# Feed-forward input transposed by a 32x32-block VectorE operation and sixteen SBUF-to-SBUF DMAs a group, in place of eight TensorE transposes

**Profile.** The page is one execution under the profiler, slowest core; times in us unless marked ns, Lnnn a source line. Parts: engine busy times, 40 slices in busy tenths (PEclk is TensorE's granted clock), DMA queues, the critical chain, the costliest instruction groups (busy, mean ns, idle before and its releaser), DMA issues.

```text
span 980.2 us, 36967 instructions
## 1 busy us (share of the span) xinstructions
PE 893.9 (91%) x14408; PEld 758.8 (77%) x14408; DVE 735.9 (75%) x1824; ACT 568.3 (58%) x1358; POOL 292.7 (30%) x344
## 2 busy tenths in 40 slices
PE   3889889888889888889789999999999999999996
PEld 2777777777777777777667898888888888888885
DVE  5888889989888988889766756666666666666664
ACT  3776777777777777777645556333333333444441
POOL 3464556556556555556450000000000000000000
PEclk9999999999999999999999999999999999999999
DMA  6311111111111111110039991111111111111101
GB/s 174 89 40 33 32 43 32 32 43 32 32 43 32 32 43 32 32 43 21 3 86 231 219 228 33 43 43 43 43 48 59 43 43 43 43 43 43 43 22 43
DMA packets 35335, 56.50 MB, mean 58 GB/s; under 512 B 3684, under 2 KB 28900, under 8 KB 35300
## 3 DMA queue, kind: packets, MB, share of 16 engines
q1 hardware_dynamic: 35300, 56.02, 20.0%
HBM read 39.22 MB, written 8.39 MB: 49 GB/s over the span
## 4 chain that ended last, share of the span: by engine, by line
issue 55%; DVE 26%; PE 14%; DVEq 3%; DMA 1%; POOL 0%; SPq 0%; POOLq 0%; ACT 0%
DVE scores_sb L656 7%; PE psum L818 5%; DVE scratch L581 4%; PE psum L867 4%; DVE q_norm L687 3%; DVE state_sb L596 2%; PE psum L860 2%; DVE stream L643 2%; DVE den L680 2%; PE psum L873 2%; DVE q_norm L678 1%; DVE den_inv L685 1%; DVE den_max L683 1%; DVE scratch L577 1%; DVEq L577 1%
## 5 line engine op out<-in xcount | busy, mean ns | idle before, releaser
L530 ACT ACTIVATE split_store<-psum 128x512 fp32r<-128x512 f32 x128 | 76.8, 600 | 206.2 <-PE psum L818 206.0
L818 PE MATMUL psum<-wqkv_hl,split_store 128*128 128x512 f32 (+1 forms) x768 | 171.0, 359 | 19.4 <-DVE wqkv_hl L563 9.5
L1060 PE MATMUL psum<-w_hl,split_store 128*128 128x512 f32 x512 | 182.8, 401 | 0.0
L818 PE MATMUL psum<-wqkv_hl,w_hl 128*128 128x512 f32 x768 | 181.7, 395 | 0.0
L818 PEld LDWEIGHTS psum<-wqkv_hl,w_hl 128*128 128x128 f32 x768 | 143.2, 188 | 34.1
L818 PEld LDWEIGHTS psum<-wqkv_hl,split_store 128*128 128x128 f32 x768 | 120.1, 193 | 39.0 <-issue 16.6
L373 POOL TENSOR_TENSOR rstd<-var,exponent 128x4 f32<-128x4 f32 x16 | 16.1, 1008 | 444.9 <-DVE var L635 444.9
L1062 PE MATMUL psum<-w_hl,split_store 128*128 128x256 f32 x512 | 143.8, 281 | 0.0
L786 DVE TENSOR_TENSOR split_store<-scratch,split_store 128x512 fp32r<-128x512 f32 x128 | 88.6, 693 | 60.7 <-ACT scratch L534 60.6
L1060 PEld LDWEIGHTS psum<-w_hl,split_store 128*128 128x128 f32 x512 | 96.2, 188 | 23.3
L997 PE MATMUL psum<-split_store 128*128 128x256 f32 (+1 forms) x576 | 93.6, 324 | 4.3 <-DVE split_store L722 2.6
(11 more groups left out here) (99 smaller groups left out, 1652.7 us busy)
## 6 DMA issues: line engine op xcount, KB each, us to landing
slot<-factors SPq DMA_DIRECT2D x64, 320.0 KB, 4.7
xT_in<-xT SPq DMA_DIRECT2D x64, 128.0 KB, 2.0
stream<-x SPq DMA_DIRECT2D x64, 128.0 KB, 2.1
scratch<-stream SPq DMA_DIRECT2D x16, 512.0 KB, 2.9
out<-stream SPq DMA_DIRECT2D x16, 512.0 KB, 2.9
slot<-w_qkv SPq DMA_DIRECT2D x2, 384.0 KB, 4.1
slot<-w_out SPq DMA_DIRECT2D x1, 256.0 KB, 4.8
const_sb<-consts SPq DMA_DIRECT2D x1, 161.0 KB, 4.7
```

What stands on the lines that cost most here:

```text
L530: copy(hT_hl[:, 0, f, :], bank[f % RING], ACT.Gelu_apprx_tanh)
L818: product = mm(to, left[a], right[b], start=start and first and i == 0, stop=(last and i == 2) or not start, skip_group_check=not start)
L1060: mm(to.rearrange("p (a n) -> p a n", a=2), high, w2_hl[:, :, f, :], start=(f == 0), stop=True, skip_group_check=True)
```

**Old kernel.**

- Time, median of 3: 982.92 us (979.42 to 983.47)
- Profiled execution, its own time: 982.45 us
- Its span: 980.2 us
- TensorE busy: 893.9 us, 91%
- VectorE busy: 735.9 us, 75%
- ScalarE busy: 568.3 us, 58%
- GpSimd busy: 292.7 us, 30%
- DMA packets: 35335, 56.50 MB
- 640 to 824 us, feed-forward: TensorE busy: 184.00 of 184.00 us
- the same stretch: VectorE, ScalarE busy: 120.36, 77.42 us
- the same stretch: share of the 16 DMA engines: 0.12
- one ScalarE operation over 128x512 (L530), mean: 600 ns
- one VectorE add over 128x256 (L795), mean: 425 ns

**Task.**

```python
def _L0_ffn_ref(x, fc1_A, fc1_B, fc2_A, fc2_B, fc1_logits, fc2_logits):
    W1 = _compose_weight(fc1_logits, fc1_A, fc1_B)   # top 32 of 64, softmax, sum of A_k @ B_k: 256 x 1024
    W2 = _compose_weight(fc2_logits, fc2_A, fc2_B)   # 1024 x 256
    h = jax.nn.gelu(jnp.einsum('bsd,df->bsf', x, W1))
    return jnp.einsum('bsf,fd->bsd', h, W2)

x = L0_attn_x
x = _layernorm(x + _L0_attn_ref(x, L0_attn_w_qkv, L0_attn_w_out), axis=-1)
x = _layernorm(x + _L0_ffn_ref(x, ...), axis=-1)
```

**Patch.** The input of the feed-forward is transposed by VectorE and DMAs.

TensorE no longer transposes. VectorE turns each 32x32 block of the copied group within its place, in one operation over 128 x 1024 elements. SyncE then issues sixteen DMAs, each for 32 partitions, that put the blocks in their places in what was `v_half`; each moves eight runs of 32 elements (128 bytes) per partition. ScalarE and VectorE split from SBUF instead of PSUM. The turn of group g + 2 stands at the end of group g in VectorE's program, and the sixteen issues at the start of `group_step` in SyncE's. For the first group turn and placing stand inside the second factor product, for the second one ahead of the loop over groups.

```diff
@@ -137,6 +137,10 @@
 
         gelu_out = scratch[:, 0:2]
         x1_group = scratch[:, 2:4].rearrange("p a b -> p (a b)").rearrange("p (t d) -> p t d", t=GROUP)
+
+        x1_blocks = feat[:].rearrange("p a d -> p (a d)")
+        x1T_flat = v_half[:].rearrange("p a b d -> p (a b d)")
+        x1T = x1T_flat.rearrange("p (j k n) -> p k j n", j=GROUP, k=KT)
         x1T_hl = wqkv_hl[:].rearrange("p a k n -> p (a k n)")[:, 0:2 * KT * GROUP * P]\
             .rearrange("p (a k n) -> p a k n", a=2, k=KT)
         stats2 = sb("stats2", [P, GROUP, 6])
@@ -277,14 +281,28 @@
 
             def copy_x1(g):
 
+                if starts_late(g):
+
+                    sp.wait_ge(x1_turned, g)
                 sp.wait_ge(x1_ready, (g + 1) * GROUP)
-                if starts_late(g):
-
-                    sp.wait_ge(x1T_psum, 2 * g)
                 sp.dma_start(x1_group, stream[:, bass.ds(g * GROUP, GROUP), :]).then_inc(x1_copied, 16)
 
+            def place_blocks(g):
+
+
+                sp.wait_ge(x1_turned, g + 1)
+                block = P // 4
+                for a in range(4):
+                    for b in range(4):
+                        src, to = (m[i * block:(i + 1) * block].rearrange("p (m b c) -> p m b c", m=GROUP * KT, b=4)
+                                   for m, i in ((x1_blocks, a), (x1T_flat, b)))
+                        sp.dma_start(to[:, :, a, :], src[:, :, b, :]).then_inc(x1T_landed, 16)
+
             copy_x1(0)
-            with sp.Fori(1, ROUNDS) as r:
+            for s in range(SLOTS):
+                gather(1, SLOTS + s, s, False)
+            place_blocks(0)
+            with sp.Fori(2, ROUNDS) as r:
                 for s in range(SLOTS):
                     gather(1, r * SLOTS + s, s, False)
             result_out = out.rearrange("(g t p) d -> g p t d", t=GROUP, p=P)
@@ -292,12 +310,14 @@
             def group_step(g, has_next, has_third):
                 if has_third:
                     copy_x1(g + 2)
+                    place_blocks(g + 2)
 
                 sp.wait_ge(result_ready, g + 1)
                 sp.dma_start(result_out[bass.ds(g, 1)].rearrange("a p t d -> p (a t) d"),
                              stream[:, bass.ds(g * GROUP, GROUP), :]).then_inc(stored, 16)
 
             copy_x1(1)
+            place_blocks(1)
             group_loop(sp, group_step)
             sp.wait_ge(stored, 16 * GROUPS)
 
@@ -477,11 +497,11 @@
             split_k(0, 0)
             tile_loop(act, step)
 
-            def move_x1T(g, first_bank):
-
+            def move_x1T(g):
+
+                act.wait_ge(x1T_landed, 256 * (g + 1))
                 for k in range(KT):
-                    act.wait_ge(x1T_psum, 2 * g + k + 1)
-                    copy(x1T_hl[:, 0, k, :], bank[first_bank + k], ACT.Copy).then_inc(x1T_high, 1)
+                    copy(x1T_hl[:, 0, k, :].rearrange("p (j n) -> p j n", j=GROUP), x1T[:, k], ACT.Copy).then_inc(x1T_high, 1)
 
             def split_factors(fc, n, s):
                 act.wait_ge(s_slot[s], 32 * (fc * ROUNDS + n + 1))
@@ -514,7 +534,7 @@
             for s in range(SLOTS):
                 split_factors(1, ROUNDS - 1, s)
                 if s == 0:
-                    move_x1T(0, 0)
+                    move_x1T(0)
 
             act.wait_ge(pair_summed, 2 * PAIRS)
             for k in range(2):
@@ -533,7 +553,7 @@
                         act.wait_ge(h_low, g * FB + f - 1)
                     copy(gelu_out[:, f % 2], bank[f % RING], ACT.Gelu_apprx_tanh).then_inc(h_act, 1)
                 if has_next:
-                    move_x1T(g + 1, 4)
+                    move_x1T(g + 1)
 
             group_loop(act, group_step)
 
@@ -729,12 +749,20 @@
                     nc.vector.tensor_scalar(row, row, mean1[:, bass.ds(t, 1)],
                                             rstd1[:, bass.ds(t, 1)], ALU.subtract, ALU.mult).then_inc(x1_ready, 1)
 
-            def split_x1T(g, first_bank):
+            def turn_blocks(g):
+
+                dve.wait_ge(x1_copied, 16 * (g + 1))
+                if starts_late(g):
+
+                    dve.wait_ge(x1T_landed, 256 * g)
+                nc.vector.transpose(x1_blocks, x1_group.rearrange("p t d -> p (t d)")).then_inc(x1_turned, 1)
+
+            def split_x1T(g):
                 for k in range(KT):
 
                     dve.wait_ge(x1T_high, 2 * g + k + 1)
-                    nc.vector.tensor_tensor(x1T_hl[:, 1, k, :], bank[first_bank + k], x1T_hl[:, 0, k, :].bitcast(F32),
-                                            ALU.subtract).then_inc(x1T_low, 1)
+                    high, low = (x1T_hl[:, i, k, :].rearrange("p (j n) -> p j n", j=GROUP) for i in range(2))
+                    nc.vector.tensor_tensor(low, x1T[:, k], high.bitcast(F32), ALU.subtract).then_inc(x1T_low, 1)
 
             for s in range(SLOTS):
                 split_factors(0, 0, s)
@@ -755,13 +783,14 @@
                 if s == 0:
                     dve.wait_ge(rstd1_ready, 1)
                     normalise1(0)
+            turn_blocks(0)
             with dve.Fori(1, ROUNDS - 1) as n:
                 for s in range(SLOTS):
                     split_factors(1, n, s)
             for s in range(SLOTS):
                 split_factors(1, ROUNDS - 1, s)
                 if s == 0:
-                    split_x1T(0, 0)
+                    split_x1T(0)
             for k in range(2):
 
                 dve.wait_ge(w2_high, k + 1)
@@ -786,7 +815,7 @@
                     nc.vector.tensor_tensor(hT_hl[:, 1, f, :], gelu_out[:, f % 2], hT_hl[:, 0, f, :].bitcast(F32),
                                             ALU.subtract).then_inc(h_low, 1)
                 if has_next:
-                    split_x1T(g + 1, 4)
+                    split_x1T(g + 1)
                 for j in range(GROUP):
                     n = g * GROUP + j
                     row = flat(stream[:, bass.ds(n, 1), :])
@@ -801,8 +830,11 @@
                         normalise1(g + 2)
                 dve.wait_ge(stats2_ready, (g + 1) * GROUP)
                 moments(stats2, moments2, 2 + 2 * g, mean2, var2, var2_ready)
+                if has_third:
+                    turn_blocks(g + 2)
 
             normalise1(1)
+            turn_blocks(1)
             group_loop(dve, group_step)
             finish_group(GROUPS - 1)
 
@@ -997,15 +1029,6 @@
                         last = mm(to, part[a][:, left], part[b][:, right], start=start and i == 0, stop=True,
                                   skip_group_check=True)
                 last.then_inc(pair_summed, 1)
-
-            def transpose_x1(g, first_bank):
-                pe.wait_ge(x1_copied, 16 * (g + 1))
-                for k in range(KT):
-                    for j in range(GROUP):
-                        last = nc.tensor.transpose(bank[first_bank + k][:, j * P:(j + 1) * P],
-                                                   x1_group[:, j, k * P:(k + 1) * P], const("ident"))
-                    last.then_inc(x1T_psum, 1)
-
 
             pe.wait_ge(qk_used, TILES)
             pe.wait_ge(o_used, TILES)
@@ -1020,13 +1043,9 @@
                 add_pair(1, 0, s, s == 0)
 
             pe.wait_ge(w1_low, SLOTS)
-            with pe.Fori(1, ROUNDS - 1) as n:
+            with pe.Fori(1, ROUNDS) as n:
                 for s in range(SLOTS):
                     add_pair(1, n, s, False)
-
-            transpose_x1(0, 0)
-            for s in range(SLOTS):
-                add_pair(1, ROUNDS - 1, s, False)
 
 
             def group_step(g, has_next, has_third):
@@ -1043,8 +1062,6 @@
                 if not starts_late(g):
 
                     pe.wait_ge(w2_low, 2)
-                if has_next:
-                    transpose_x1(g + 1, 4)
                 for j in range(GROUP):
                     n = g * GROUP + j
                     if j >= 2 or starts_late(g):
```

More of the change, by code:

```diff
@@ L186, in build_program @@
              "w2_high", "w2_low", "var1_ready", "rstd1_ready"))
-        (x1_ready, x1_copied, x1T_psum, x1T_high, x1T_low, h_psum, h_act, h_low, y2_psum, y2_small, y2_added,
+        (x1_ready, x1_copied, x1_turned, x1T_landed, x1T_high, x1T_low, h_psum, h_act, h_low, y2_psum, y2_small, y2_added,
          stats2_ready, var2_ready, rstd2_ready, result_ready, stored) = (sem(n) for n in (
-             "x1_ready", "x1_copied", "x1T_psum", "x1T_high", "x1T_low", "h_psum", "h_act",
+             "x1_ready", "x1_copied", "x1_turned", "x1T_landed", "x1T_high", "x1T_low", "h_psum", "h_act",
              "h_low", "y2_psum", "y2_small", "y2_added", "stats2_ready", "var2_ready", "rstd2_ready", "result_ready",
```

**Forecast.** The prediction took the loop from VectorE's turn through DMA landing, splits and adds to bind the feed-forward, not TensorE: +18 us over 14 groups and 4 to 6 at the start, giving 1005 us, range 970 to 1060.

**Effect.** Run time went up by 3.4%.

The kernel is slower: 1016.09 us (median of 4, 1014.28 to 1019.23) against 982.24 us of the kernel before (median of 4), ratio 1.034, 95% interval 1.032 to 1.037. The span of the profiled execution grew from 980.2 to 1012.5 us. The time lies inside the range that was given.

What follows compares the result with a forecast made beforehand.

Steps and rivals of the forecast that it cites:

- sign: Whole kernel: slower than the kernel before, chance 0.70; same 0.08, faster 0.22.
- The saving: Feed-forward, TensorE: removing sixteen sets of transposes is worth about 15 us, a group taking 22.4 us instead of 23.38.
- The chain in the loop: Feed-forward loop: turn to landing, estimated at 12.5 us, plus 12.2 us; binds above 10.2, a group taking 24.7 us.
- The reason for the length of the chain: Turn to landing: 6.9 us of issue and 2.0 to land if pieces are free; 4,096 small pieces raise it to 12.5.
- The start: Ahead of the loop: VectorE waits for the second copy and turn, factor gathers queue behind sixteen issues; 4 to 6 us.
- The steady share: Feed-forward loop: 14 groups each lose 1.3 us to the chain, +18 us.
- The other side: Pieces are free, turn to landing stays near 9.3 us, TensorE stays full: about 972 us; chance of faster 0.22.

**Why the prediction was right in sign and in the waits it named, and where its terms were off.**

The main cause of the 34 us: the new transposition puts sixteen DMA issues of 0.65 us on SyncE one behind the other, and these 10.4 us stand in three chains that other engines wait for. With the turn moved ahead of each group's fourth tile, the kernel took 988.1 us and not 1016.1; with the first placing behind the gathers as well and the second group prepared ahead of the loop, 972.0 us, with the same DMAs and the same number of pieces. With four DMAs a group in place of sixteen, which carry as many pieces, it took 973.9 us with turn and issues left where they were. The kernel before took 982.2 us.

- **The saving.** The forecast took 15 us for the transposes that TensorE no longer makes, a group of 22.4 us in place of 23.38. In the three kernels whose loop has no wait for the DMAs (the turn moved ahead of the fourth tile, all three moves, four DMAs a group) a group takes 22.49 us, 0.88 less than before. Right, and a little generous.
- **The chain in the loop.** The forecast named the chain turn, issues, landing, split, adds, third tile, moments, gave it the time from turn to landing plus 12.2 us, and let it bind above 10.2 us. It bound: the time from the end of the turn to the first split was 11.8 us, where 12.5 was forecast, and a group took 24.33, where 24.7 was forecast. From 640 us on TensorE waited 23.8 us in all in front of the second product. The chain was right, and its size near. The turn itself took 1.25 us, not 1.4. The Trainium skill's VectorE: DVE Perf Modes, section The three transpose paths, has VectorE turn only 32x32 blocks in their places; the trace agrees in so far as one operation of 1.25 us left the sixteen DMAs to be done.
- **The reason for the length of the chain was wrong.** The forecast took 6.9 us for sixteen issues and 2.0 to land, and put the 3 us or so above that down to the 4,096 pieces of 128 bytes. With seven eighths of the pieces left out the sixteen issues took 10.02 us in place of 10.43, and a group 23.7 in place of 24.33; with all the pieces in four DMAs, 2.80 us and 22.49. The term that was mis-sized is the issue: 0.43 us by the row from the start of the kernel, 0.65 us here, 10.4 in all. That 12.5 lay near 11.8 is luck in part: too much for the pieces stood in for too little for the issues. The Trainium skill's DMA: Bandwidth & Descriptors, section Why small descriptors are slow (HBM only), exempts copies within SBUF from the penalty on small pieces. The runs agree: the share of the 16 DMA engines between 700 and 900 us was 0.25 with 4,096 pieces a group of 24.33 us and 0.15 with 512 a group of 23.7, which is 0.25 x 24.33 - 0.15 x 23.7 = 2.5 us of sixteen engines for 3,584 pieces. By this estimate a piece of 128 bytes keeps one engine busy for some 11 ns, 12 GB/s, where the gathers of factors moved 233 GB/s with all sixteen engines busy, 14.6 GB/s each.
- **The start was mis-sized.** The forecast gave 4 to 6 us to both places ahead of the loop. The product of the second factors grew by 9.0 us: SyncE came to the next gathers of factors only behind the sixteen issues, TensorE stood idle for 9.2 us, and then its granted clock was 0.83 for 12 us. With these issues behind the last gather the product took 49.5 us and not 59.5; with seven eighths of the pieces left out and the issues where they were, still 59.5. The first group cost another 9.6 us: VectorE waited 3.0 us for a copy ahead of its first GELU split, then 6.7 us for the DMAs, and TensorE idled 5.4 us and ran at a granted clock of 0.55 for the next 6. With the second group prepared during the factor product, the stretch from the second weight to the end fell from 407.6 to 397.1 us.
- **The steady share was over-sized.** The forecast had 14 groups lose 1.3 us each, 18 in all. Once settled the loop lost 0.96 us a group over twelve groups, 11.6 us. The two groups ahead of these lost 7.5 us, and mostly not for the late start, as they still took 27.5 and 26.1 us, in place of 28.1 and 26.1, with the second group prepared ahead. In the first of the two the last of the sixteen DMAs landed 3.4 us after its issue in place of 1.9, and behind TensorE's wait of 2.75 us its granted clock was 0.73 for 5 us. Why that DMA landed late is open; with an eighth of the pieces none of these sixteen took over 1.8 us. The last group gave 2.4 us back. The start forecast too low and the loop too high partly cancel, which is luck: 1005 us against 1016.
- **The other side.** The forecast's 972 us, for pieces that are free and issues that fit the slack, is what the kernels with four DMAs (973.9) and with all three moves (972.0) took. Off the chain, or behind four issues, the pieces were free. In the changed kernel they weren't quite: leaving out seven eighths of them gave back 11.4 of the 34 us, while the sixteen issues, with next to nothing to move, still left the kernel 22.5 us slower than before the change.

What isn't settled is why an issue takes 0.65 us here and 0.43 to 0.47 at the start of the kernel. The number of pieces explains 0.03 of it. Part may lie in the form of copy: in the changed kernel one plain copy of 512 KB within SBUF took 0.56 us to issue, and a store of as much to DRAM 0.39. This was not tested.

**What to carry to other kernels.**

When work moves from a busy engine to DMAs whose landing another engine waits for, count the DMAs first and their bytes last, and take the price of an issue from rows of the same form of copy. Then follow the landed tile to the instruction that waits for it, in that engine's program order: a split that stands ahead of an unrelated add makes the add, and the bank behind it, wait for the DMA too. Queues in program order also carry a burst of issues into whatever the same queue feeds next, here the gathers of weights.

**What the runs showed of the hardware.**

- SyncE issued the sixteen SBUF-to-SBUF copies 0.65 us apart with 256 pieces each and 0.63 us apart with 32; four copies over 128 partitions with 1,024 pieces each took 0.70 us each. Between these three forms the price of an issue hardly differs.
- One 32x32-block turn of 128 x 1024 float32 took 1.245 to 1.249 us on VectorE, SBUF to SBUF, in all fifteen cases behind 600 us in the changed kernel.
- A hole of TensorE can cost more than its length. In the changed kernel, after 5.4 us without a product, eight products of 128x512 took 0.63 us in place of 0.40, and the granted clock of that stretch, 0.55, is near the lower level of 1.2 GHz. After 2.75 us it was 0.73 from 660 to 665 us; after the 1.6 us that TensorE waits in each later group it stayed at 1.00. The stretch behind the 5.4 us:

```profile
630.00:636.00 6.00, 6.00 (x21) 5.08 (x21) 3.42 (x11) 0.00 (x0) 0.00 (x0) 0.55 0.22 87
636.00:640.00 4.00, 4.00 (x21) 3.35 (x20) 2.24 (x11) 0.40 (x1) 0.00 (x0) 1.00 0.00 0
```
